# Another order of all engines' work in a convolution, attention and experts kernel, with the opening's loads and warm-up matmuls moved

## The chip, the cores and the metric

The kernel runs on 8 cores of one Trainium2 chip. Each core computes 4 of the 32 images by itself; nothing passes between cores. The time is the device time in microseconds of the slowest core. A run is compared with others by its median.

## The reference

Each image has 128 channels and 32 x 32 = 1024 places. It goes through attention over places with a group norm before it, then a cosine attention over tokens, then a layer of 8 experts of which each token uses 2. Cut to what matters:

```python
# image -> image: group norm, then attention over the 1024 places
h = group_norm(x, gn_w, gn_b).reshape(B, C, H * W)
q, k, v = split(einsum('oc,bcn->bon', qkv_w, h) + qkv_b)
attn = softmax(einsum('bcn,bcm->bnm', q, k) * C ** -0.5)
x = x + proj_w @ einsum('bcm,bnm->bcn', v, attn) + proj_b
# tokens: squared cosine scores
t = to_tokens(x)
n = layer_norm(t); xn = n / norm(n)
t = t + softmax((xn @ xn.T) ** 2) @ n
# experts: shared branch and the two best of eight
f = layer_norm(t)
shared = (silu(f @ shared_gate) * (f @ shared_up)) @ shared_down
combine = top-2 scores of softmax(f @ router), zero elsewhere
y[e] = (silu(f @ W_gate[e]) * (f @ W_up[e])) @ W_down[e]
t = t + shared + sum over e of combine[:, e] * y[e]
```

All tensors are float32.

## The kernel before

**Stages of one image.** `n` is the image, `t` one of 8 tiles of 128 places, `k` one of 2 halves of 512 places.

1. Group norm: `load_image`, VectorE's `channel_half` and `channel_sums`, TensorE's `group_means` (line 922), VectorE's `group_variance`, a power on GpSimd (`group_rstd`), `group_scale`, `group_shift`. ScalarE's `h_high` and VectorE's `h_exact` make the normed image in two parts, high and low, whose product of three matmuls stands for a float32 one.
2. `queries(n)` on TensorE, `query_hi` on ScalarE, `query_lo` on VectorE; `scores(n, t)` (lines 893 to 896), `row_max` on VectorE (1434), `exp0` on ScalarE (609).
3. For image 0 TensorE transposes the exponentials (`turn_weights`, 1002) and ScalarE copies them (`read_turned`). For the others VectorE transposes blocks of 32 (`transpose_blocks`, 1442) and `move_blocks(n, r, a)` shuffles them by DMA: four issues for a pair `r` of tiles and a quadrant `a`, 16 per pair, nearly all on SyncE's queue (374), some on ScalarE's (726). `attend(n, t)` (991) waits for its pair's landing.
4. `project_attended`, `add_attended` (with `skip`, the tokens with the shift row, made by `bias_tokens` on GpSimd, line 492), then the first layer norm and `cosine_tokens`; `turn_cosine`, `gram(n, t)` (1033 to 1041), `exp1` on ScalarE, `context_tile(n, t)` (1053), `add_context`.
5. Second layer norm: `ln2_variance`, a power on GpSimd (`ln2_powers`, 519), `normalise2` (1660), `turn_normed2` (1064), `normed2_hi`, `normed2_lo`, `route` (1075), `pick_experts` and `combine_picks` (to line 1582).
6. `turn_combine` (1094) and `read_combine`; the weights of the experts go out to a scratch tensor (`spread_store`) and come back spread over partitions (`spread_load`, 354 on SyncE and 711 on ScalarE, two issues each of 256 KB). `shared` and `expert(n, k, q)` (887 to 889) with a silu on ScalarE and `gated` on VectorE; `weigh(n, k, q)` multiplies by the spread weights, half `k = 0` on GpSimd (482), half `k = 1` on VectorE (1520); `down(n, k, q)` (1105, 1109) sums up, `write_result` and `store_result` end it.

**Buffers.** TensorE's results go into three slots of two banks each, given in turn. The list `USES` is the order in which they are given: each use waits until its slot's use three places earlier has been read. Two further banks, `total[k]`, collect sums in the order of the list `SUMS`. `load_tokens(n)` fills one of two buffers `imageT`; `load_image(n)` the one buffer `image`, once the image before is split (`h_done`). The experts' weights go first into a part of `e1` and are split by VectorE's `split_weight(0)` to `(3)`, of which the first waits for all ten of their loads.

**Order.** Each engine's program is a list of such calls, written out by hand: SyncE's behind line 376, GpSimd's behind 522, ScalarE's behind 728, TensorE's behind 1119, VectorE's behind 1735. Semaphores hold the data dependences, so an order changes when work is done and not what is computed. TensorE's list begins with 16 matmuls of an identity (`warm_up`, 1117), before the first group's means:

```python
warm_up(9)
warm_up(2)
warm_up(3)
warm_up(1)
warm_up(1)
group_means(0)
```

Of the kernel before, what the change touches and what calls it, by code (L numbers as in the profile page):

```python
# [17 lines left out]
K = N // CHUNK  # L18
# [18 lines left out]
    (("turned", 2), 0), (("turned", 3), 0), ("groups", 1), (("scores", 4), 0), (("scores", 5), 0),  # L37
# [5 lines left out]
    (("gram", 2), 0), ("attended", 1), (("scores", 5), 2), (("gram", 3), 0), (("gram", 4), 0), (("gram", 5), 0),  # L43
    ("groups", 3), (("scores", 6), 2), (("gram", 6), 0), (("scores", 7), 2), ("shift", 3), (("gram", 7), 0),
# [5 lines left out]
    (("gram", 6), 1), (("scores", 6), 3), (("gram", 7), 1), (("scores", 7), 3), ("cosine", 2), ("normed2", 1),  # L50
    ("router", 1), ("shared", 1), ("attended", 3), ("combine", 1), (("expert", 0, 0), 1), (("expert", 0, 1), 1),
    (("expert", 0, 2), 1), (("expert", 0, 3), 1), (("gram", 0), 2), (("expert", 1, 0), 1), (("expert", 1, 1), 1),
    (("gram", 1), 2), (("expert", 1, 2), 1), (("expert", 1, 3), 1), (("gram", 2), 2), (("gram", 3), 2),
    (("gram", 4), 2), (("gram", 5), 2), (("gram", 6), 2), (("gram", 7), 2), ("cosine", 3), (("gram", 0), 3),
    (("gram", 1), 3), (("gram", 2), 3), (("gram", 3), 3), (("gram", 4), 3), (("gram", 5), 3), ("normed2", 2),
    ("router", 2), (("gram", 6), 3), (("gram", 7), 3), ("shared", 2), (("expert", 0, 0), 2), ("combine", 2),
# [19 lines left out]
def build(nc, x, x_tokens, gn_w, gn_b, qkv_w, qkv_b, proj_w, proj_b, router, s_gate, s_up, s_down, w_gate, w_up, w_down,  # L76
          scratch, out):
    ctx = ExitStack()
    with ctx:
# [225 lines left out]
        def _(eng):  # L305
# [78 lines left out]
            move_blocks(1, 0, 1)  # L384
            move_blocks(1, 0, 0)
            move_blocks(1, 0, 3)
            move_blocks(1, 1, 0)
            move_blocks(1, 1, 2)
            move_blocks(1, 1, 1)
            move_blocks(1, 2, 3)  # L390
            move_blocks(1, 2, 2)
# [6 lines left out]
            move_blocks(2, 0, 2)  # L398
            load_tokens(2)
            move_blocks(2, 0, 1)  # L400
            move_blocks(2, 0, 3)
            move_blocks(2, 1, 0)
            move_blocks(2, 1, 2)
            move_blocks(2, 2, 1)
            move_blocks(2, 1, 3)
            move_blocks(2, 1, 1)
            move_blocks(2, 3, 0)
            move_blocks(2, 3, 3)
            move_blocks(2, 2, 2)
            move_blocks(2, 3, 1)  # L410
            move_blocks(2, 3, 2)
            spread_store(0)
# [1607 lines left out]
```

## Time and profile before

| | us |
|---|---|
| median of 3 runs | 352.38 (351.13 to 387.83) |
| the profiled execution, its own time | 354.9 |
| its span on the slowest core (core 1) | 353.2 |
| spans of all cores | 347.6 to 353.2 |

| engine | busy us | share of the span |
|---|---|---|
| TensorE matmul | 334.9 | 95% |
| TensorE weight load | 304.1 | 86% |
| VectorE | 233.6 | 66% |
| ScalarE | 171.8 | 49% |
| GpSimd | 59.2 | 17% |

The busy time of TensorE is a model of pipelined matmuls: one may begin while the one before it still drains, so a group's start to start is shorter than its duration. "Idle before" names the engine or DMA whose event released an instruction. The chain that ended last is 59% TensorE, 13% VectorE and 12% SyncE's queue. SPq and ACTq are the queues of DMA issues of SyncE and ScalarE: their duration is that of the issuing instruction, not of the transfer.

### The profile page before, as it was taken

How to read it: one execution, taken by the hardware profiler on the slowest of the kernel's cores; microseconds unless marked ns; L12 is line 12 of the kernel's file. 1: busy time of each engine (PE TensorE's matmuls, PEld its weight loads, DVE VectorE, ACT ScalarE, POOL GpSimd, SP SyncE). 2: the span in 40 equal slices, each digit the busy share in tenths (PEclk: the TensorE clock that was granted, in tenths of full speed). 3: DMA queues.
4: the chain of work that ended last, by engine and by line, in shares of the span. 5: the costliest groups of instructions: out<-in, count | busy, mean ns of one | idle time of the engine just before them, and what ended most of it. 6: DMA issues, size and time to landing. Idle time of an engine off the chain costs nothing.

```text
span 353.2 us, 6353 instructions; the slowest of 8 cores (347.6 to 353.2 us)
## 1 busy us (share of the span) xinstructions
PE 334.9 (95%) x2342; PEld 304.1 (86%) x2342; DVE 233.6 (66%) x610; ACT 171.8 (49%) x313; POOL 59.2 (17%) x56
## 2 busy tenths in 40 slices
PE   6699999899999999999999999989999999979996
PEld 6578989678899999987989998868999999768886
DVE  2685578898888885857745784733770734987544
ACT  2276852265675514336774323349864566233330
POOL 2102000350022320017300010032210100250050
PEclk9999999999999999999999999999999999998999
DMA  5620214543555142094135314192100000900191
GB/s 124 118 76 0 76 46 105 142 112 92 148 130 133 40 107 74 14 178 110 33 98 142 99 43 131 27 161 56 58 3 3 0 2 8 228 7 1 46 243 74
DMA packets 27631, 29.03 MB, mean 82 GB/s; under 512 B 7184, under 2 KB 20944, under 8 KB 27600
## 3 DMA queue, kind: packets, MB, share of 16 engines
q1 hardware_dynamic: 22912, 24.10, 28.0%
q10 hardware_dynamic: 4688, 4.53, 5.5%
q8 instruction: 18, 0.29, 0.4%
q14 instruction: 13, 0.11, 0.2%
HBM read 13.80 MB, written 2.23 MB: 45 GB/s over the span
## 4 chain that ended last, share of the span: by engine, by line
PE 59%; DVE 13%; SPq 12%; DMA 6%; issue 4%; ACT 2%; POOL 2%; ACTq 1%; DVEq 0%; POOLq 0%
PE total L1053 11%; PE total L991 10%; SPq L374 10%; PE total L1109 6%; DMA e0T<-combine_scratch 3%; PE slot L893 3%; PE slot L887 3%; PE slot L894 3%; PE slot L896 3%; PE slot L889 2%; PE slot L888 2%; DMA e0T<-blocks 2%; PE slot L1041 2%; DVE blocks L1442 2%; PE slot L1002 2%
## 5 line engine op out<-in xcount | busy, mean ns | idle before, releaser
L991 PE MATMUL total<-e0T,imageT 128*128 128x128 f32 x512 | 61.2, 276 | 3.2 <-DMA e0T<-blocks 3.2
L991 PEld LDWEIGHTS total<-e0T,imageT 128*128 128x128 f32 x512 | 59.0, 192 | 5.3 <-DMA e0T<-blocks 2.7
L1053 PE MATMUL total<-x,e 128*128 128x128 f32 x512 | 60.4, 275 | 0.0
L1053 PEld LDWEIGHTS total<-x,e 128*128 128x128 f32 x512 | 59.3, 192 | 0.8
L609 ACT ACTIVATE e<-slot,negmax 128x1024 f32<-128x1024 f32 x32 | 35.6, 1113 | 27.5 <-DVE negmax L1434 20.4
L1434 DVE TENSOR_REDUCE negmax<-slot 128x1 f32<-128x1024 f32 x32 | 38.8, 1216 | 15.0 <-PE slot L896 14.2
L1513 DVE TENSOR_TENSOR e0T<-silu,slot 128x512 f32<-128x512 f32 x32 | 21.7, 684 | 24.4 <-ACT silu L666 24.3
L666 ACT ACTIVATE silu<-slot 128x512 f32<-128x512 f32 x32 | 19.0, 598 | 33.6 <-PE slot L889 29.1
L482 POOL TENSOR_TENSOR e0T<-e0T 128x512 f32<-128x512 f32 x16 | 21.4, 1368 | 78.5 <-DMA e0T<-combine_scratch 78.5
L1109 PE MATMUL total<-routed_down,e0T 128*128 128x128 f32 x256 | 32.5, 281 | 0.9 <-POOL e0T L482 0.9
L1109 PEld LDWEIGHTS total<-routed_down,e0T 128*128 128x128 f32 x256 | 31.0, 196 | 1.7 <-POOL e0T L482 1.5
L1442 DVE STREAM_TRANSPOSE blocks<-e 128x1024 f32<-128x1024 f32 x24 | 29.3, 1232 | 3.6 <-DMA e0T<-blocks 2.3
L893 PE MATMUL slot<-h_hi,u_hi 128*128 128x512 f32 x64 | 26.9, 420 | 1.6 <-DVE u_lo L1393 1.4
L894 PE MATMUL slot<-h_lo,u_hi 128*128 128x512 f32 x64 | 25.1, 393 | 0.0
L640 ACT ACTIVATE e<-slot 128x1024 f32<-128x1024 f32 (+3 forms) x32 | 22.4, 700 | 5.0 <-PE slot L1037 5.0
L642 ACT ACTIVATE e<-e 128x1024 f32<-128x1024 f32 (+3 forms) x32 | 23.6, 738 | 0.9
L638 ACT ACTIVATE e<-slot 128x256 f32<-128x256 f32 (+2 forms) x24 | 14.2, 593 | 19.9 <-PE slot L1041 15.2
L519 POOL TENSOR_TENSOR ln_rstd<-ln_base,exponents 128x8 f32<-128x8 f32 x4 | 6.6, 1640 | 86.4 <-DVE ln_base L1713 86.4
L512 POOL TENSOR_TENSOR ln_pow<-ln_base,exponents 128x16 f32<-128x16 f32 x4 | 11.6, 2908 | 54.3 <-DVE ln_base L1682 54.3
L1520 DVE TENSOR_TENSOR e0T<-e0T 128x512 f32<-128x512 f32 x16 | 14.0, 886 | 10.0 <-DMA e0T<-combine_scratch 9.6
L896 PE MATMUL slot<-h_hi,u_lo 128*128 128x512 f32 x64 | 19.8, 391 | 0.0
L893 PEld LDWEIGHTS slot<-h_hi,u_hi 128*128 128x128 f32 x64 | 12.1, 188 | 4.9 <-DVE u_lo L1393 1.9
(209 smaller groups left out, 623.5 us busy)
## 6 DMA issues: line engine op xcount, KB each, us to landing
e0T<-blocks SPq DMA_DIRECT2D x160, 64.0 KB, 2.0
e0T<-combine_scratch SPq DMA_DIRECT2D x24, 256.0 KB, 6.8
image<-in_x SPq DMA_DIRECT2D x8, 256.0 KB, 4.3
imageT<-in_x_tokens SPq DMA_DIRECT2D x4, 512.0 KB, 6.2
e0T<-blocks ACTq DMA_DIRECT2D x32, 64.0 KB, 2.2
out<-tokens SPq DMA_DIRECT2D x8, 256.0 KB, 2.6
e0T<-combine_scratch ACTq DMA_DIRECT2D x8, 256.0 KB, 7.3
e<-in_L_ffn_W_gate SPq DMA_DIRECT2D x1, 256.0 KB, 6.7
```

Source lines behind the costliest of these rows:

```text
L374: eng.dma_start(by_quad[32 * c:32 * c + 32, r, :, a, :], blocks[32 * a:32 * a + 32, pair % 2, c])\
L609: eng.activation(e0[:, t % 2, :], whole(slot), ACT.Exp, bias=negmax[:, t:t + 1], accum_out=den[:, t:t + 1]).then_inc(slot_read[slot], 1)
L640: eng.activation(e1[:, t, own], whole(slot)[:, own], ACT.Square).then_inc(slot_read[slot], 1)
L642: eng.activation(e1[:, t, own], e1[:, t, own], ACT.Exp, accum_out=e1_rows[:, n % 2, 0, t:t + 1])\
L893: eng.matmul(slots[slot][:, k, :], a_hi, b_hi[:, cols(k)], start=True, stop=False)
L894: eng.matmul(slots[slot][:, k, :], a_hi, b_lo[:, cols(k)], start=False, stop=False)
L896: last = eng.matmul(slots[slot][:, k, :], a_lo, b_hi[:, cols(k)], start=False, stop=True)
L991: last = eng.matmul(total[k][:, tile(j)].rearrange("p (a j) -> p a j", a=QUADS), imageT[n % 2][:, m, :], exps[:, m], start=(m == 0), stop= ...
L1053: last = eng.matmul(total[k][:, tile(j)], e1[:, t, tile(i)], x1[n % 2][:, t, :], start=(t == 0 and j == 0), stop=(t == T - 1 and j == TK - ...
L1109: last = eng.matmul(total[k][:, tile(j)], hidden[:, q, tile(k * TK + j)], routed_down[:, q, :], start=False, stop=(q == Q - 1 and j == TK ...
L1434: eng.tensor_reduce(negmax[:, t:t + 1], whole(slot), AX.X, ALU.max, negate=True).then_inc(max_done, 1)
L1442: eng.transpose(blocks[:, pair % 2, :, half, :].rearrange("p c (m j) -> p m c j", j=32), e0[:, t % 2, :].rearrange("p (m c i) -> p m c i", ...
```

## The change

The same calls stand in another order on all five engines, with `USES` rewritten to the new order of TensorE. One wait is new: `load_tokens(0)` waits until the first image's second half has landed. The number of warm-up matmuls falls from 16 to 13, and they stand in three places. Cut to the places where the order differs most:

```diff
 # load_tokens, SyncE
+                if n == 0:
+                    eng.wait_ge(image_loaded[K - 1], 16)
 # SyncE
             load_image(0)
             load_group()
-            load_experts()
             load_image(1)
             load_tokens(0)
+            load_experts()
+            load_tokens(1)
             load_image(2)
-            load_tokens(1)
...
+            move_blocks(1, 3, 2)
             move_blocks(1, 3, 3)
             move_blocks(1, 3, 0)
             load_image(3)
-            move_blocks(1, 3, 2)
...
+            load_tokens(3)
             spread_store(0)
             spread_load(0, 0, 0)
-            load_tokens(3)
             spread_load(0, 1, 0)
...
             store_result(0, 0)
+            move_blocks(3, 1, 1)
+            move_blocks(3, 2, 3)
+            move_blocks(3, 1, 2)
             move_blocks(3, 1, 0)
             move_blocks(3, 2, 2)
-            move_blocks(3, 1, 2)
-            move_blocks(3, 2, 3)
+            store_result(0, 1)
 # GpSimd
             ln2_powers(0)
-            weigh(0, 0, 0)
             bias_tokens(3)
-            for i in range(1, 4):
+            for i in range(0, 4):
                 weigh(0, 0, i)
 # ScalarE
-            exp0(0, 4)
-            exp0(0, 5)
+            for i in range(4, 7):
+                exp0(0, i)
+            h_high(1, 0, 1)
+            read_turned(4)
+            read_turned(5)
             scale_values(1)
-            exp0(0, 6)
-            read_turned(4)
-            h_high(1, 0, 1)
-            read_turned(5)
             exp0(0, 7)
             query_hi(1)
...
             gate_silu(1, 0, 2)
             spread_load(1, 1, 0)
+            spread_load(1, 1, 1)
             gate_silu(1, 0, 3)
-            spread_load(1, 1, 1)
             gate_silu(1, 1, 0)
...
-            read_combine(2)
             shared_gate_silu(2)
             gate_silu(2, 0, 0)
+            read_combine(2)
 # TensorE
             warm_up(9)
-            warm_up(2)
-            warm_up(3)
-            warm_up(1)
-            warm_up(1)
             group_means(0)
             fold_queries()
+            warm_up(2)
+            warm_up(1)
             first_fold()
+            warm_up(1)
             first_shift()
...
             expert(1, 1, 0)
-            expert(1, 1, 1)
             down(1, 0, 0)
             gram(2, 1)
+            expert(1, 1, 1)
...
-            for i in range(0, 4):
-                expert(2, 1, i)
+            expert(2, 1, 0)
+            expert(2, 1, 1)
             down(2, 0, 0)
+            expert(2, 1, 2)
+            expert(2, 1, 3)
             turn_normed2(3)
 # VectorE
+            pad_shared()
             channel_half(0, 0)
...
-            pad_shared()
             first_shift_read()
...
-            split_weight(0)
...
             h_exact(1)
+            split_weight(0)
             row_max(0, 7)
...
             gated(0, 1, 0)
+            gated(0, 1, 1)
+            weigh(0, 1, 0)
             ln1_stats_half(2, 0)
-            gated(0, 1, 1)
+            ln1_stats_half(2, 1)
             gated(0, 1, 2)
-            weigh(0, 1, 0)
-            ln1_stats_half(2, 1)
             weigh(0, 1, 1)
+            gated(0, 1, 3)
             row_max(3, 0)
-            gated(0, 1, 3)
...
             gated(2, 1, 1)
-            weigh(2, 1, 0)
             normalise2(3)
-            weigh(2, 1, 1)
             gated(2, 1, 2)
             normed2_lo(3)
             gated(2, 1, 3)
+            weigh(2, 1, 0)
+            logits_less_max(3)
+            weigh(2, 1, 1)
+            write_result(2, 0)
             weigh(2, 1, 2)
-            logits_less_max(3)
-            write_result(2, 0)
             weigh(2, 1, 3)
             pick_experts(3)
```

## Rows read from the trace of the kernel before

**Rows 1.** View of cores: span, mean granted TensorE clock of a core.
```profile
core 1: 353.2 us, clock 0.994
```

**Rows 2.** Waits of TensorE: total us, times, longest.
```profile
PE total L1109 <- POOL e0T L482: 0.9, 2, 0.5
```

**Rows 3.** Timeline, opening: start, us, engine, line, operation [idle before <-releaser].
```profile
3.27 4.21 PE L1117 MATMUL total<-ident 128*128 128x128 f32 x18 [3.27 <-POOL group_mean L474]
7.02 0.16 DVE L1613 SCALAR_TENSOR_TENSOR gn_sums<-gn_sums,gn_msqs 128x1 f32<-128x1 f32 x1
9.13 0.28 PE L922 MATMUL slot<-gn_sums,group_mean 128*128 128x2 f32 x2
11.65 0.49 PE L929 MATMUL slot<-first_diagonal,qk_turned 128*128 128x128 f32 x2 [1.35 <-DVE first_scale L1370]
13.33 0.91 DVE L1349 MEMSET shared_hidden<- 64x1024 f32 x1 [0.16 <-issue]
14.72 1.05 ACT L595 ACTIVATE u_hi<-slot,first_bias 128x256 fp32r<-128x256 f32 x2 [2.18 <-DVE first_bias L1385]
15.77 0.50 PE L893 MATMUL slot<-h_hi,u_hi 128*128 128x512 f32 x1 [1.45 <-DVE u_lo L1393]
```

**Rows 4.** Stretches of core 5: us, PE, PEld, DVE, ACT, POOL, clock, DMA.
```profile
10.00:20.00 10.00, 7.88 (x28) 6.02 (x29) 5.82 (x18) 3.31 (x8) 0.28 (x1) 0.66 0.52 136
```

**Rows 5.** Timeline, SyncE's issues in the opening.
```profile
12.88 0.92 SPq L334 DMA_DIRECT2D image<-in_x  x2
```

**Rows 6.** Timeline, TensorE, image 0 to image 1.
```profile
44.03 1.04 PE L1002 MATMUL slot<-ident,e 128*128 128x128 f32 x8
```

**Rows 7.** Timeline around the load of image 3.
```profile
85.88 2.63 SPq L334 DMA_DIRECT2D image<-in_x  x2
93.27 3.84 PE L991 MATMUL total<-e0T,imageT 128*128 128x128 f32 x32 [0.59 <-DMA e0T<-blocks]
```

**Rows 8.** Timeline, combine stage of image 0.
```profile
159.78 2.38 POOL L492 TENSOR_TENSOR skip<-imageT,shift_rows 128x1024 f32<-128x1024 f32 x1 [1.49 <-DMA imageT<-in_x_tokens]
160.57 0.48 PE L893 MATMUL slot<-h_hi,u_hi 128*128 128x512 f32 x1
161.46 1.25 DVE L1520 TENSOR_TENSOR e0T<-e0T 128x512 f32<-128x512 f32 x1 [3.84 <-DMA e0T<-combine_scratch]
```

**Rows 9.** Timeline, combine stage of image 1.
```profile
229.92 3.65 ACTq L711 DMA_DIRECT2D e0T<-combine_scratch  x2
235.27 0.50 PE L887 MATMUL slot<-x_hi,gate_hi 128*128 128x512 f32 x1 [1.36 <-DVE e0T L1513]
235.66 1.29 POOL L482 TENSOR_TENSOR e0T<-e0T 128x512 f32<-128x512 f32 x1 [26.43 <-DMA e0T<-combine_scratch]
```

**Rows 10.** Timeline, L1660 for image 1, then the end of image 2.
```profile
209.27 2.14 DVE L1660 TENSOR_SCALAR normed<-tokens,ln_negmean,ln_rstd 128x128 f32<-128x128 f32 x8
...
308.69 5.45 POOL L482 TENSOR_TENSOR e0T<-e0T 128x512 f32<-128x512 f32 x4
310.53 1.25 DVE L1520 TENSOR_TENSOR e0T<-e0T 128x512 f32<-128x512 f32 x1
311.71 4.05 DVE L1660 TENSOR_SCALAR normed<-tokens,ln_negmean,ln_rstd 128x128 f32<-128x128 f32 x8
315.81 1.09 PE L1064 MATMUL slot<-ident,normed 128*128 128x128 f32 x8 [1.96 <-DVE normed L1660]
327.47 0.28 DVE L1582 TENSOR_TENSOR combine<-probs,picked 128x64 f32<-128x64 f32 x1
329.56 0.27 PE L1094 MATMUL slot<-ident,combine 128*128 128x128 f32 x1
```

**Rows 11.** Stretches of core 1: columns as in rows 4.
```profile
320.00:330.00 10.00, 10.00 (x69) 9.68 (x69) 7.18 (x23) 2.63 (x4) 0.00 (x0) 0.83 0.01 2
```

**Rows 12.** Timeline of core 6: last L1064 and L1094.
```profile
311.93 1.09 PE L1064 MATMUL slot<-ident,normed 128*128 128x128 f32 x8 [1.97 <-DVE normed L1660]
324.05 0.27 PE L1094 MATMUL slot<-ident,combine 128*128 128x128 f32 x1
```

More of the change, by code:

```diff
@@ L756, in _ @@
             exp0(1, 0)
+            exp0(1, 1)
             read_attended(0, 0)
-            exp0(1, 1)
             exp0(1, 2)
@@ L809, in _ @@
             exp1(1, 0)
-            exp0(3, 0)
-            exp0(3, 1)
+            for i in range(0, 3):
+                exp0(3, i)
             exp1(1, 1)
-            exp0(3, 2)
             exp0(3, 3)
-            for i in range(2, 5):
+            for i in range(2, 6):
                 exp1(1, i)
             exp0(3, 4)
-            exp1(1, 5)
             exp0(3, 5)
@@ L849, in _ @@
             cosine_hi(3, 0)
+            cosine_hi(3, 1)
             exp1(2, 7)
-            cosine_hi(3, 1)
-            for i in range(0, 5):
+            for i in range(0, 4):
                 exp1(3, i)
             normed2_hi(2)
+            exp1(3, 4)
             exp1(3, 5)
@@ L865, in _ @@
             gate_silu(2, 0, 3)
-            for i in range(0, 4):
+            for i in range(0, 3):
                 gate_silu(2, 1, i)
             normed2_hi(3)
+            gate_silu(2, 1, 3)
             logit_exps(3)
@@ L1150, in _ @@
             queries(1)
+            attend(0, 3)
             project_shift(1)
             turn_weights(6)
-            attend(0, 3)
             turn_weights(7)
-            for i in range(0, 4):
+            for i in range(0, 3):
                 scores(1, i)
-            for i in range(4, 7):
-                attend(0, i)
+            attend(0, 4)
+            scores(1, 3)
+            attend(0, 5)
+            attend(0, 6)
             project_attended(0, 0)
@@ L1212, in _ @@
             route(0)
-            attend(2, 5)
             shared(0)
-            attend(2, 6)
-            attend(2, 7)
+            for i in range(5, 8):
+                attend(2, i)
             turn_combine(0)
             project_attended(2, 0)
+            expert(0, 0, 0)
             project_attended(2, 1)
-            for i in range(0, 4):
+            for i in range(1, 4):
                 expert(0, 0, i)
@@ L1226, in _ @@
             down(0, 0, 0)
-            scores(3, 0)
-            scores(3, 1)
+            for i in range(0, 3):
+                scores(3, i)
+            gram(1, 1)
             down(0, 0, 1)
+            scores(3, 3)
             down(0, 0, 2)
-            scores(3, 2)
-            gram(1, 1)
-            scores(3, 3)
             down(0, 0, 3)
@@ L1272, in _ @@
             expert(1, 1, 0)
-            expert(1, 1, 1)
             down(1, 0, 0)
             gram(2, 1)
+            expert(1, 1, 1)
+            down(1, 0, 1)
+            gram(2, 2)
+            down(1, 0, 2)
             expert(1, 1, 2)
-            for i in range(1, 4):
-                down(1, 0, i)
             expert(1, 1, 3)
-            gram(2, 2)
+            down(1, 0, 3)
             down(1, 1, 0)
@@ L1334, in _ @@
                 expert(3, 0, i)
-            for i in range(0, 4):
-                expert(3, 1, i)
-            for i in range(0, 3):
-                down(3, 0, i)
-            down(3, 1, 0)
-            down(3, 0, 3)
-            for i in range(1, 4):
+            for i in range(0, 3):
+                expert(3, 1, i)
+            down(3, 0, 0)
+            expert(3, 1, 3)
+            for i in range(1, 4):
+                down(3, 0, i)
+            for i in range(0, 4):
                 down(3, 1, i)
@@ L1976, in _ @@
             gated(3, 0, 0)
-            gated(3, 0, 1)
             write_result(2, 1)
-            gated(3, 0, 2)
-            gated(3, 0, 3)
+            for i in range(1, 4):
+                gated(3, 0, i)
             gated(3, 1, 0)
@@ L1983, in _ @@
             weigh(3, 1, 0)
+            weigh(3, 1, 1)
             gated(3, 1, 2)
+            write_result(3, 0)
             gated(3, 1, 3)
-            for i in range(1, 4):
-                weigh(3, 1, i)
-            write_result(3, 0)
+            weigh(3, 1, 2)
+            weigh(3, 1, 3)
             write_result(3, 1)
```

211 lines of the change are left out of this document (103 added, 108 removed).

## The prediction

> **What bounds the kernel now.** I read the page first: the TensorE line of busy times, then the slices. TensorE is busy for 334.9 of 353.2 us, and the list of matmuls does not change but for the warm-ups, so a new order can win only idle time of TensorE, warm-up matmuls and stretches at the lower clock. The view of cores says whose time counts: the slowest of eight [rows 1]. In the view of waits, filtered to TensorE, the column to look at is the releaser [rows 2]. The timeline gives the places: the opening [rows 3], small stalls in the middle [rows 6 to 9], and one lull near the end [rows 10], followed by a stretch at a lower granted clock [rows 11]. Elsewhere TensorE starts one matmul behind the other, and an instruction that comes a microsecond earlier on another engine is worth nothing there.
>
> **Opening, TensorE.** Before, 16 warm-up matmuls (32 passes) stand ahead of `group_means(0)`, which starts at 9.13, although its input is ready at 7.02 + 0.16 = 7.18 [rows 3]. Now 9 stand there: 18 passes, which are over at 3.27 + 4.21 = 7.48, and matmuls overlap by some 0.2, so group means start at 7.3: -1.8. Four others (eight passes, 4.21 / 18 = 0.23 each at most) lie around `fold_queries` and `first_fold`, where TensorE had waited 1.35 for the group's scale: between 0 and +0.5, and I take 0, since six of the passes, 1.4 at most, lie in that wait.
>
> **Opening, VectorE.** `pad_shared` (its larger memset took 0.91, to 14.24) stood in front of the read of the shift, which released ScalarE's first `u_hi` at 14.72 [rows 3]. It moves to the front, where VectorE waits for the image. With the smaller memset before it that is -1.0 (0 if the first queries on TensorE are what ends last then). The first scores (15.77) come near 13.
>
> **Opening, queue.** The experts' weights were issued by SyncE ahead of image 1, whose turn came at 12.88 [rows 5]. Behind image 1 and tokens 0 their ten microseconds of issuing lie at about 10 to 21. Their reader `split_weight(0)` moves behind `h_exact(1)`, which leads up to the queries of image 1 and the transposes at 44.03 [rows 6]. Image 1 comes some 4 us earlier and nobody waited for it. I take 0; if the weights landed after `h_exact(1)`, VectorE's next row maximum would be late, us for us.
>
> **Clock.** Fewer warm-ups could cost more than they free. On core 5 the granted clock is 0.66 over 10 to 20 us [rows 4]: part of it at 1.2 GHz, after TensorE had idled between small matmuls; 0.34 of 10 us is a price of 3.4. In the new order both idle stretches of the opening (1.35 and 1.45 on core 1, [rows 3]) shrink to about 0.5. I take 0 and keep +3.4 as the bound. The Trainium skill (TensorE: Matmul & The Clock Gate, Part 1) says that the engine falls back to the lower clock after idling, and that warming up is a matter of time and not of a number of matmuls. By that rule the three matmuls dropped matter only by the time that they filled; with a fall here the opening would come to -2.8 + 3.4 = +0.6.
>
> **Image 0 to image 1.** ScalarE now makes `h_high(1)` before it copies the later transposed tiles, and `exp0(0,7)` and `query_hi(1)` come behind more copies. `turn_weights(7)`, at 44.03, reuses the slot that VectorE's `query_lo(1)` frees, and it had no room [rows 6]. Between 0 and +1; I take +0.5.
>
> **Image 3's load.** SyncE issued it ahead of `move_blocks(1,3,2)` and needed 2.63 for it; TensorE then waited 0.59 for the last blocks [rows 7]. Now it stands behind the moves: -0.6.
>
> **Combine stage, image 0.** Tokens 3 were issued between the spread loads; GpSimd waited for them, added them from 159.78 for 2.38 and only then weighed on [rows 8]. Now they are issued and added earlier, and TensorE's two waits for `weigh`, 0.9 together, go [rows 2]. Against it, VectorE's `weigh(0,1,0)` moves in front of `gated(0,1,2)`. Before, it waited for its rows until 161.46, 3.84 us, so from 157.62 [rows 8]. `gated(0,1,2)` frees the slot of `scores(3,0)`, wanted at 160.57, and behind that matmul group wait a row maximum, an exponential and the shuffle. With 0.5 MB of tokens out of the way (they landed at 159.8) I expect the rows some 3 us earlier, at 158.5; then 0.7 for the multiply, 1.7 for statistics and 0.7 for `gated` end at about 161.7: a stall of 1.2. Together +0.3. Bounds: -0.9 (rows early), and +3.6 (rows at 161.46, `gated` done at about 165.1, a stall of 4.5).
>
> **Shuffles.** `move_blocks` are permuted, mostly inside a pair; their number per pair is the same and SyncE's issuing too. I take 0, within the wait of 0.6 that such a landing costs now [rows 7], either way.
>
> **Combine stage, image 1.** ScalarE's queue issues spread loads between the experts' silus. One pair took 3.65, and TensorE's `expert(1,1,0)` waited 1.36 until 235.27 [rows 9]. Now the next pair too is issued before `gate_silu(1,0,3)`, and `down(1,0,0)` stands ahead of `expert(1,1,0)`, though its `weigh` on GpSimd ran only from 235.66 to 236.95 [rows 9]. TensorE would wait for that instead: about 2.2 in place of 1.36, +0.8 on a core whose ring is full. Where it isn't, this costs 0.
>
> **The end.** `weigh(2,1,0)` leaves the place before `normalise2(3)`, which can start at 310.53 instead of 311.71; TensorE's wait for it was 1.96 [rows 10]. -1.1. `normalise2(3)` took 4.05 beside four multiplies of GpSimd (5.45 / 4 = 1.36 each), 2.14 elsewhere [rows 10]; I keep 4.05. Bounds: 2.14, where the whole wait goes (-1.96), and 2.14 + 3 * 1.36 = 6.2 (+1.0). The Trainium skill (SBUF — State Buffer, SBUF: two separate sides) says that VectorE and GpSimd hold a shared pair of ports as a lock, for a whole instruction. By that rule an earlier start into the same four multiplies can meet one more of them, which would turn -1.1 into about +0.2. `read_combine(2)` now stands behind two silus, so its spread loads go out later; the weighs on GpSimd stand behind `ln2_powers(3)` until 308.69 [rows 10], and a stall at `down(2,0,0)` would be exchanged for the one at `turn_normed2(3)`: 0.
>
> **Clock at the end.** After the lull the granted clock is 0.83 over 320 to 330 [rows 11]. From `turn_normed2(3)` to `turn_combine(3)` core 1 needs 329.56 - 315.81 = 13.75, core 6, at the full clock, 324.05 - 311.93 = 12.12 [rows 10, 12]: the fall costs 1.6. A lull of 0.9 instead of 2 may avoid it; I take half, -0.8. Where it is avoided, `combine` (ready at 327.75, and now with two multiplies more before it, 1.3) becomes what TensorE waits for, by up to 1.0.
>
> **Sum** for core 1: -1.8 - 1.0 + 0.5 - 0.6 + 0.3 + 0.8 - 1.1 - 0.8 = -3.7. Its span of 353.2 becomes 349.5, and with the 1.7 around it the execution's 354.9 becomes 351.2. The median of the runs shown is 352.38, 2.5 below that execution. Cores without a full ring save the 0.8 too, -4.5; I go between, -4.1: **348.3 us**.
>
> **Rivals.**
> *All gains, no costs.* Rows early, no full ring, no late slot, the clock stays up: -1.8 - 1.0 - 0.6 - 0.9 - 1.1 - 1.6 = -7.0, of which `combine` takes back up to 1.0: 345.4 to 346.4. For it: core 6 shows no fall today.
> *Given back in the combine stages.* Both queues as slow as on core 1, the rows for `weigh(0,1,0)` at 160 (+1.5), the second pair on the full ring another 1.5: -4.1 + 3.0 = -1.1, 351.3. For it: the slowest core sets the time.
> *Slower.* `weigh(0,1,0)` ahead of `gated(0,1,2)`: if the rows land as late as before, TensorE stands 4.5, not 1.2 (+3.3), and a lull that long brings the lower clock, as at the end (+1.6) or as on core 5 (+3.4): 348.3 + 4.9 to 6.7 = 353.2 to 355. It decides against the change from rows at about 161 on. Against it: less data in the same queue, issued earlier.
> *The change does not do what it says.* TensorE waits for the image in place of the warm-ups, where the second half lands late: only the -1.0 of the opening is left, 350.1.
>
> **Numbers.** Forecast (346.5 to 350) 0.60; all gains 0.16; given back, or the opening lost (350 to 352.4), 0.17; the slower mechanism 0.05; surprises 0.02. A measurement of this kernel can tell about 2% from no change, so below 345.3 or above 359.4. Faster 0.12, within 0.85, slower 0.03. The range that leaves out 2 in 10 is 344.8 to 351.5.
>
> **What would show it.** Group means at 7.3 and first scores near 13 (at 15 the opening failed); no wait before the last attended matmuls of image 1; TensorE's wait before `scores(3,0)` and VectorE's before its first `weigh` (over 4 is the slower rival); TensorE's wait before the last `turn_normed2`, near 0.9, and the granted clock behind it, 1.00 or 0.83. The prediction is wrong if the middle, which I hold at one pace, gets a new wait of several microseconds, most likely on a shuffle whose move now stands behind the next pair's.

## The result and the profile after

The changed kernel takes 349.3 us, the median of five executions (348.5 to 350.4); the kernel before has 352.7 over four. On 8 cores an execution now and then shows a lower granted clock on one die and takes some per cent longer, like the 387.8 in the table before; such executions are left out of every figure here. The ratio is 0.991 with an interval of 0.989 to 0.9935. Run once more with the experiments it gave 0.990 (0.986 to 0.993). So it is 3.1 to 3.7 us faster, less than the 2% that counts as a difference here. The forecast was 348.3. The profiled execution took 348.8, with spans of 343.0 to 347.0 on the eight cores, where before had 347.6 to 353.2:

```profile
core 1: 347.0 us, clock 0.995
core 2: 347.0 us, clock 0.995
core 7: 343.2 us, clock 0.995
```

Each execution also gives the span of every core. As a mean over cores and executions it falls from 349.2 (executions of the kernel before beside the experiments) to 345.0, 4.2 us; the mean of the slowest core falls from 351.4 to 347.6. I use these two below, since most experiments move the one more than the other.

**The waits of TensorE**, core 1 (who waits, for whom: us, times, longest), against [rows 2]:

```profile
PE total L1108 <- POOL e0T L484: 2.2, 3, 1.3
PE slot L921 <- DVE gn_sums L1615: 1.2, 1, 1.2
PE total L990 <- DMA e0T<-blocks: 1.2, 2, 0.9
PE slot L1032 <- ACT e L610: 0.4, 1, 0.4
PE slot L886 <- DVE tokens L1464: 0.4, 1, 0.4
```

The 1.96 before the last `turn_normed2` and the 1.36 before an expert [rows 9, 10] are gone. What is new is a wait of group means for the image (line 921), one of `gram` for a slot that `exp0` on ScalarE frees (line 1032), one of an expert for `add_attended` on VectorE (line 886, near 222), and, mostly at the end, of `down` for GpSimd (three waits, 1.26 the longest). The wait near 222 is 0.4 on all eight cores. It stands in place of one for a shuffle's landing near 217, which was 0.24 to 0.76 on all eight cores before and is gone. It comes in every kernel below that has the warm-ups' edit, and on at most one core of those that have not.

**Opening**, timeline of core 2, where the image is early, then of core 1, where it is late, against [rows 3]:

```profile
1.21 0.91 DVE L1351 MEMSET shared_hidden<- 64x1024 f32 x1 [0.16 <-issue]
7.03 0.16 DVE L1615 SCALAR_TENSOR_TENSOR gn_sums<-gn_sums,gn_msqs 128x1 f32<-128x1 f32 x1
7.25 0.38 PE L921 MATMUL slot<-gn_sums,group_mean 128*128 128x2 f32 x2
9.87 0.49 PE L928 MATMUL slot<-first_diagonal,qk_turned 128*128 128x128 f32 x2 [0.68 <-DVE first_scale L1372]
12.94 0.51 PE L892 MATMUL slot<-h_hi,u_hi 128*128 128x512 f32 x1 [0.39 <-DVE u_lo L1395]
...
8.27 0.16 DVE L1615 SCALAR_TENSOR_TENSOR gn_sums<-gn_sums,gn_msqs 128x1 f32<-128x1 f32 x1
8.48 0.38 PE L921 MATMUL slot<-gn_sums,group_mean 128*128 128x2 f32 x2 [1.23 <-DVE gn_sums L1615]
14.16 0.50 PE L892 MATMUL slot<-h_hi,u_hi 128*128 128x512 f32 x1 [0.40 <-DVE u_lo L1395]
```

VectorE's memset for `pad_shared` now runs at 1.21, before the image. On core 2 group means start at 7.25 and the first scores at 12.94, as forecast (7.3, near 13). On core 1 the sums over the image are ready at 8.27 + 0.16 and TensorE stands for 1.23. Such a wait (0.2 to 1.5) is on four of the eight cores. First scores come at 13.7 as a mean over the cores, where before had 15.9: -2.2. (The expectations below were written with 13.6 and 2.3.)

**Shuffle and combine stages**, timeline of core 1, against [rows 5, 7 to 9]:

```profile
10.13 0.80 SPq L336 DMA_DIRECT2D image<-in_x  x2
90.79 1.39 PE L990 MATMUL total<-e0T,imageT 128*128 128x128 f32 x11
...
146.71 2.40 POOL L494 TENSOR_TENSOR skip<-imageT,shift_rows 128x1024 f32<-128x1024 f32 x1 [19.38 <-DVE tokens L1464]
154.82 0.81 DVE L1522 TENSOR_TENSOR e0T<-e0T 128x512 f32<-128x512 f32 x1 [1.00 <-DMA e0T<-combine_scratch]
158.18 0.48 PE L892 MATMUL slot<-h_hi,u_hi 128*128 128x512 f32 x1
...
225.78 4.42 ACTq L712 DMA_DIRECT2D e0T<-combine_scratch  x4
230.24 1.09 ACT L667 ACTIVATE silu<-slot 128x512 f32<-128x512 f32 x2 [3.97 <-issue]
231.04 1.16 PE L1108 MATMUL total<-routed_down,e0T 128*128 128x128 f32 x8 [0.37 <-POOL e0T L484]
```

Image 1 is issued at 10.13 instead of 12.88. The last attended matmuls of image 1 (from 90.79) wait for nothing. GpSimd adds tokens 3 at 146.71, long before its multiplies. VectorE's wait for its first rows of weights is 1.00, not 3.84, and `scores(3,0)` starts at 158.18 without a wait. In image 1's combine stage ScalarE issues two spread loads (four transfers) in one stretch of 4.42 and its next silu comes 3.97 late, yet TensorE waits only 0.37.

**End**, timeline of core 2, against [rows 10]:

```profile
302.34 1.64 POOL L521 TENSOR_TENSOR ln_rstd<-ln_base,exponents 128x8 f32<-128x8 f32 x1 [25.25 <-DVE ln_base L1715]
303.94 2.52 POOL L484 TENSOR_TENSOR e0T<-e0T 128x512 f32<-128x512 f32 x2
306.15 2.20 DVE L1662 TENSOR_SCALAR normed<-tokens,ln_negmean,ln_rstd 128x128 f32<-128x128 f32 x8
309.30 1.04 PE L1063 MATMUL slot<-ident,normed 128*128 128x128 f32 x8
309.68 2.52 POOL L484 TENSOR_TENSOR e0T<-e0T 128x512 f32<-128x512 f32 x2 [3.21 <-DMA e0T<-combine_scratch]
312.71 0.28 PE L1074 MATMUL slot<-router_parts,x_hi 128*128 128x16 f32 x1 [0.54 <-DVE x_lo L1496]
```

Two stretches of core 1 (columns as in rows 4), against [rows 11]:

```profile
310.00:320.00 10.00, 8.73 (x57) 8.35 (x57) 7.69 (x18) 3.59 (x5) 2.50 (x2) 0.83 0.00 1
320.00:330.00 10.00, 10.00 (x58) 8.59 (x57) 6.42 (x14) 3.82 (x7) 0.00 (x0) 1.00 0.08 26
```

`normalise2(3)` takes 2.20 instead of 4.05, and all but its first 0.3 lies where GpSimd waits for rows, 306.46 to 309.68. TensorE's `turn_normed2` starts at once, on all eight cores. The granted clock still falls, 0.83 over 310 to 320 on core 1.

**Where it went, by stages.** Starts of marker matmuls on TensorE, mean over the eight cores of the profiled execution (each stage holds the same matmuls in both kernels, but for the warm-ups):

| marker | before | after | difference |
|---|---|---|---|
| first scores | 15.9 | 13.7 | -2.2 |
| `project_attended(0)` | 56.2 | 54.0 | -2.2 |
| `turn_cosine(0)` | 73.7 | 70.6 | -3.0 |
| `turn_normed2(0)` | 131.7 | 129.5 | -2.1 |
| `turn_normed2(1)` | 209.8 | 207.7 | -2.1 |
| `turn_combine(1)` | 222.7 | 219.9 | -2.9 |
| `turn_normed2(2)` | 280.5 | 277.8 | -2.6 |
| `turn_normed2(3)` | 313.2 | 307.8 | -5.4 |
| end of TensorE | 346.8 | 341.9 | -5.0 |

(The differences are taken before rounding.)

So there are two gains, the opening and the end of image 2, and the middle gives and takes under 1 us at a time. The stage up to the last `turn_normed2` is 2.8 shorter, more than the 1.96 and 0.25 of idle time that went; behind it 0.5 is given back, to new waits for GpSimd and for `combine`. This profiled execution of before was 0.8 slow as a mean over the cores (350.0, all executions 349.2), so the last difference overstates.

### The profile page after: what moved, and what is told of

Same layout as the page of the kernel before. It is cut to its first block, busy times and chain, and to the rows that moved or that the text cites. A ratio compares the mean times of both kernels' runs of the same rounds, so it can differ in the third digit from the quotient of the medians.

```text
span 347.0 us, 6339 instructions; the slowest of 8 cores (343.0 to 347.0 us)
## 1 busy us (share of the span) xinstructions
PE 333.8 (96%) x2336; PEld 303.2 (87%) x2336; DVE 230.8 (66%) x610; ACT 169.4 (49%) x311; POOL 58.5 (17%) x56
## 4 chain that ended last, share of the span: by engine, by line
PE 65%; DVE 12%; SPq 9%; issue 5%; DMA 5%; ACT 2%; POOL 2%; ACTq 0%; DVEq 0%; POOLq 0%
PE total L1052 13%; PE total L990 11%; PE total L1108 8%; SPq L376 8%; PE slot L892 3%; PE slot L886 3%; PE slot L893 3%; PE slot L895 3%; PE slot L888 3%; PE slot L887 3%; PE slot L1040 2%; DVE blocks L1444 2%; DMA e0T<-combine_scratch 2%; PE slot L1032 2%; PE slot L1033 2%
## 5 line engine op out<-in xcount | busy, mean ns | idle before, releaser
L484 POOL TENSOR_TENSOR e0T<-e0T 128x512 f32<-128x512 f32 x16 | 20.6, 1313 | 54.3 <-DMA e0T<-combine_scratch 54.3
L494 POOL TENSOR_TENSOR skip<-imageT,shift_rows 128x1024 f32<-128x1024 f32 x4 | 9.6, 2393 | 57.2 <-DVE tokens L1464 42.2
L1522 DVE TENSOR_TENSOR e0T<-e0T 128x512 f32<-128x512 f32 x16 | 11.6, 742 | 8.5 <-DMA e0T<-combine_scratch 8.4
```

## The experiments

Each kernel was compared with the kernel before on the same chip. The table has the ratio with its interval, the mean span over cores and executions, and the mean of the slowest core (before: 349.2 and 351.4, beside `late_parts`, `early_end` and `end_one_move` 350.9).

| kernel | what of the change is in it | ratio | mean core | slowest |
|---|---|---|---|---|
| open_warm | warm-ups | 1.001 (0.9985 to 1.003) | 349.0 | 351.5 |
| open_pad | `pad_shared` first | 0.9975 (0.995 to 1.000) | 348.4 | 350.4 |
| open_both | opening: both | 1.000 (0.998 to 1.003) | 348.2 | 351.3 |
| after_oldopen | all but the opening | 1.000 (0.998 to 1.002) | 348.6 | 351.3 |
| end_only | end | 0.993 (0.991 to 0.996) | 346.8 | 349.0 |
| open_end | opening and end | 0.996 (0.993 to 0.998) | 345.7 | 349.9 |
| after_oldend | all but the end | 0.999 (0.997 to 1.0005) | 348.2 | 350.8 |
| early_end | opening, early part, end | 0.995 (0.992 to 0.998) | 346.2 | 349.3 |
| late_parts | opening, combine stages, end | 0.991 (0.989 to 0.993) | 345.6 | 348.2 |
| after_again | all | 0.990 (0.986 to 0.993) | 344.9 | 347.7 |
| end_one_move | one call | 0.997 (0.995 to 0.999) | 348.0 | 350.1 |
| late_parts_2 | late_parts, one call moved | 0.995 (0.993 to 0.9975) | 347.0 | 349.8 |

### The opening alone

Three kernels take the opening apart. The warm-ups' edit, and the edit of `pad_shared` (VectorE):

```diff
 warm_up(9)
-warm_up(2)
-warm_up(3)
-warm_up(1)
-warm_up(1)
 group_means(0)
 fold_queries()
+warm_up(2)
+warm_up(1)
 first_fold()
+warm_up(1)
...
+pad_shared()
 channel_half(0, 0)
 first_image_lo(0)
...
 first_fold_lo()
-pad_shared()
 first_shift_read()
```

> The kernel before with two edits of the opening alone: 9 warm-ups ahead of group means and four more around the folds (12 of 16 are left), and pad_shared at VectorE's start. Theory (what the opening wins reaches the end, since TensorE has hardly any idle time behind it): group means near 7.3, first scores near 13.1 on cores whose image is early, 2.3 us earlier as a mean over the cores (before 15.9, changed kernel 13.6), and the whole is 2.3 shorter, a ratio of 0.993. Rival (absorbed): the moves between the cores don't come earlier, so TensorE's two waits for blocks near 64 and 72 us (1.1 and 1.1 as a mean before) grow by what the opening won, and the ratio is 0.998 or more.

(The moves named there pass between the partitions of one core; nothing passes between cores.)

> The kernel before with the warm-ups' edit alone; pad_shared keeps its place between first_fold_lo and the read of the shift. Theory: group means start near 7.3 instead of 9.1 on core 1 and the first scores come 1.8 us earlier where the image is on time (15.9 to 14.1), ratio 0.995. Rival (the image is the limit): TensorE waits for the sums over the image on half of the cores by up to 1.5 us, and the mean of the first scores moves by 1.2 or less. Second rival (clock): more than one core shows the lower clock between 10 and 20 us, where before one of eight did.

> The kernel before with pad_shared alone moved to VectorE's start. Theory: TensorE's wait for u_lo (1.45) shrinks by the two memsets, 1.0, first scores near 14.9 instead of 15.9, ratio 0.997. Rival: TensorE's queries are bound elsewhere and nothing moves, ratio 1.000.

Measured: each does in the opening what was expected. In `open_both` first scores come near 13.1 on cores with an early image, in `open_pad` TensorE's wait for `u_lo` is 0.38 on all cores, and in `open_warm` half of the cores wait for the image (0.6 to 1.1), as its first rival says. But the time does not follow: ratio 1.000 with both. The mean core gains 1.0 us and the slowest nothing. The stated way of losing it is not borne out: the waits near 61 and 69 do not grow (means 0.7 and 1.0). The profiled execution of `open_both` was the fastest of its kernel, 350.8, so it can't show all that the typical one loses. It shows one place, and it is not among the theories. On four of its cores VectorE's `normed1_half(2,0)`, near 225 us, takes 2.1 to 3.1 in place of 1.1, and on the two with 3.1 (cores 0 and 3) TensorE then waits 0.9 for `gated`. In the kernel before it does so on one core (2.16) and TensorE does not wait. We come back to it with the combine stages. Most of what gets lost belongs to the warm-ups: by themselves they bring first scores 1.0 earlier as a mean (15.9 to 14.9) and the mean span 0.2, where `pad_shared` brings 1.5 and 0.8. More than one cold core in the opening was not seen either: one of eight in each of `open_warm` and `open_both`, as in the kernel before.

### All but the opening

The same two edits undone in the changed kernel.

> The changed kernel with these two edits of the opening undone (16 warm-ups ahead of group means, pad_shared in its old place); the queue's order and all that follows stay changed. Theory (the parts add up): what is left is the rest of the change. By the terms of the prediction that is -4.1 + 2.8 = -1.3 us, a ratio of 0.996; by the measured 0.991 and a share of the opening of 2.3 us it is 0.998. Rival (the opening's gain is absorbed): the ratio stays at 0.991 to 0.993, since the gain lies in the end stage. First scores near 15.9, the wait before the last turn_normed2 absent as in the changed kernel.

Measured: 1.000. With the opening alone at 1.000 too, the two parts would sum up to 1.000, and the whole is at 0.990 to 0.991. The parts do not add up, and the difference of 0.009 is well outside the intervals. As a mean over the cores all but the opening is worth -0.7, the opening alone -1.0, the whole -4.2. The profile of this kernel has a wait near 203 us on six of eight cores, which the others don't have, but for one core of `after_oldend` (core 5 here):

```profile
205.02 7.38 PE L990 MATMUL total<-e0T,imageT 128*128 128x128 f32 x64 [1.01 <-issue]
221.29 3.84 PE L990 MATMUL total<-e0T,imageT 128*128 128x128 f32 x32 [0.61 <-DMA e0T<-blocks]
```

"issue" is time for which the profile shows no releaser; its cause stays open. Against `end_only` (346.8), which has only the end, the changed middle here costs 1.8. The stages show 1.1 of it between `turn_cosine(0)` and `turn_normed2(0)` (58.9 against 57.8) and 0.9 from there to `turn_normed2(1)` (78.6 against 77.7), the stretch of the wait above.

### The end

TensorE from behind `turn_normed2(2)`, VectorE from behind `combine_picks(2)`, ScalarE from `logit_exps(2)`. The core of it:

```diff
 VectorE
 gated(2, 1, 0)
 gated(2, 1, 1)
-weigh(2, 1, 0)
 normalise2(3)
-weigh(2, 1, 1)
 gated(2, 1, 2)
 normed2_lo(3)
 gated(2, 1, 3)
+weigh(2, 1, 0)
...
 ScalarE
-read_combine(2)
 shared_gate_silu(2)
 gate_silu(2, 0, 0)
+read_combine(2)
```

> The changed kernel once more, beside the others of this group on one chip, so that sums and differences can be taken. Expected: a ratio of 0.991, a mean over the cores' spans of about 345.0 (before 349.2) and a slowest core of 347.6 (before 351.4).

> The kernel before with the change's end alone: TensorE from behind turn_normed2(2), VectorE from behind combine_picks(2), ScalarE from logit_exps(2). Theory (the end works by itself): TensorE's waits of 1.96 before the last turn_normed2 and 0.25 before an expert go and up to 0.5 before the last turn_combine comes: 1.8 us less on every core, a ratio of 0.995, and normalise2(3) takes 2.2 instead of 4.05. Rival (it needs the tokens of the middle, which the changed kernel has earlier): the wait before the last turn_normed2 stays over 1 us, ratio 0.999. With the opening worth 0.0 and all but the opening worth 0.0, a third reading is that the middle loses what the end wins; then the end alone is worth 0.995 and the middle costs as much.

> The kernel before with the opening's two edits and the end's edits, middle and queues as before. If the parts add up: the opening's 0.0 to -1.0 us and the end's -1.8, a ratio of 0.993 to 0.995, and the changed kernel's 0.991 needs its middle. Rival (opening and end are the whole): the ratio is 0.991 or lower, and the middle's many moves are worth nothing together.

> The changed kernel with the end's edits undone, opening and middle changed. Theory (the end works by itself): the waits of 1.96 and 0.25 are back, 1.8 to 2.2 us more than the changed kernel, a ratio of 0.996. If the opening's gain survives only through the changed middle, this kernel is still faster than before by 2 us (0.994 to 0.996), while the opening in the kernel before was worth 1.000; if the middle costs 1.2 us by itself, it comes out at 0.999 or more.

Measured: the end works by itself, 0.993, and more than expected (0.995). The wait of 1.96 is gone on every core and `normalise2(3)` takes 2.2. Without the end the rest of the change is worth 0.999. Opening and end together give 0.996 where the whole gives 0.990: the rival "opening and end are the whole" falls, and the changed middle is needed. As a mean over the cores opening and end do add up (349.2 - 1.0 - 2.4 = 345.8, measured 345.7), and it is the slowest core that does not follow: the spans of `open_end` scatter by 2.4 us (standard deviation) where before has 1.5 and the changed kernel 1.8.

### One call at the end

```diff
 VectorE
-weigh(2, 1, 0)
 normalise2(3)
+weigh(2, 1, 0)
 weigh(2, 1, 1)
```

> The kernel before with one call moved: VectorE's weigh(2,1,0) behind normalise2(3). The prediction's term: normalise2(3) starts 1.2 us earlier, still takes 4.05 beside GpSimd's four multiplies, TensorE's wait before the last turn_normed2 shrinks from 1.96 to about 0.8; ratio 0.997. The Trainium skill (SBUF — State Buffer, SBUF: two separate sides) speaks of a shared pair of ports held as a lock; by that rule the earlier start meets one more multiply. Rival from it: normalise2(3) takes 5.4 and the wait stays near 2. Second reading, from the end alone (wait gone, 2.2 us for normalise2(3)): it is this move that does all of it, and the wait is 0. Third: the wait is gone there since ScalarE's later read_combine(2) holds GpSimd's second pair of multiplies back, which this kernel leaves as it was.

Measured: ratio 0.997 (0.995 to 0.999), and TensorE's wait is 1.24 to 1.45 over the cores instead of 1.96. The call starts earlier as expected, but it takes longer. Timeline of core 2 of this kernel:

```profile
304.05 5.05 POOL L482 TENSOR_TENSOR e0T<-e0T 128x512 f32<-128x512 f32 x4
305.29 0.69 DVE L1513 TENSOR_TENSOR e0T<-silu,slot 128x512 f32<-128x512 f32 x1 [0.78 <-ACT silu L666]
305.89 4.57 DVE L1660 TENSOR_SCALAR normed<-tokens,ln_negmean,ln_rstd 128x128 f32<-128x128 f32 x8
```

And core 2 of `end_only`:

```profile
304.91 2.52 POOL L482 TENSOR_TENSOR e0T<-e0T 128x512 f32<-128x512 f32 x2
307.13 2.18 DVE L1663 TENSOR_SCALAR normed<-tokens,ln_negmean,ln_rstd 128x128 f32<-128x128 f32 x8
309.89 2.52 POOL L482 TENSOR_TENSOR e0T<-e0T 128x512 f32<-128x512 f32 x2 [2.46 <-DMA e0T<-combine_scratch]
```

In the first, `normalise2(3)` runs from 305.89 beside GpSimd's multiplies (304.05 to 309.10) and takes 4.57; the matching start in the kernel before, 1.2 later, gave 4.05 [rows 10]. In the second GpSimd has made two multiplies by 307.43 and waits for the rows of the other two until 309.89; the call takes 2.18. So the gain is that the call falls into GpSimd's gap, and the third reading is nearest: the one move is not enough. (The later `read_combine(2)` was not run by itself, so its share is read from the traces.) What comes late is not an issue on ScalarE's own queue: SyncE stores the weights of the experts (line 343) 0.7 after `turn_combine(2)` before and 2.2 with the end's edits, as means, because `read_combine(2)` stands behind two silus. The rows come so much later, while the layer norm of image 3 is about 1 us earlier. The time fell by more than the wait did: 1.1 on the mean core for 0.65 of wait. In 58 in 100 of this kernel's spans the mean clock is 0.998 or more, before in 10.

### Early part, combine stages

`late_parts` has the opening, and then the change from image 0's combine stage on; `early_end` has the opening, the change before that stage (loads' order, `load_image(3)` behind the moves, images 0 to 2), and the end.

> The kernel before with the opening's two edits and all of the change from image 0's combine stage on (TensorE from turn_normed2(0), VectorE from combine_picks(0), ScalarE from logit_exps(0), GpSimd from ln2_powers(0), SyncE from the tokens 3 and the spread loads); the loads' order and the orders of images 0 to 2 before that stay as before. With opening and end alone the mean over the cores is 345.7 and the slowest 349.9; the changed kernel has 344.9 and 347.7. Theory (the combine stages carry the middle's worth): TensorE's waits of down for GpSimd near 163 and of expert for VectorE near 230 (up to 1.8 and 1.9 on single cores with opening and end alone) are gone, the slowest core is at 347.5 or less, ratio 0.990 or lower; if the early part of the change costs 0.8 between 71 and 130 us, as the milestones say, this kernel even beats the changed one, 346.9 for the slowest core, 0.988. Rival (the loads' order and the early part carry it): ratio 0.995, as with opening and end alone.

> The complement: the changed kernel up to image 0's combine stage (opening, loads' order, load_image(3) behind the moves, orders of images 0 to 2), the combine stages of images 0 and 1 as before, and the change's end. Theory: the waits near 163 and 230 are there again and the early part costs 0.8: mean over the cores 346.3, slowest core 350, ratio 0.996. Rival (the early part carries the middle's worth): the slowest core is near 347.7, ratio 0.990 to 0.991.

Measured: 0.991 with the combine stages, 0.995 with the early part, 0.996 with neither. So the combine stages carry the middle's worth, and the rival falls. The theory's figures are not quite reached: the slowest core is at 348.2 and not at 347.5 or less, and `late_parts` does not beat the changed kernel. And the worth is in the slowest core alone: against `open_end` it falls from 349.9 to 348.2, while the mean core stays (345.7 and 345.6). The early part costs time in its own stage: from `turn_cosine(0)` to `turn_normed2(0)` the nine profiled kernels with the old early part need 57.8 to 58.2 (means over the cores), the five with the new one 58.6 to 58.9. Among the new waits there are some for ScalarE (0.52 at 82.6 on core 0, 0.78 at 119.8 on core 2 of the changed kernel).

The traces show a stall that the combine stages remove. Timeline of `open_end`, core 7, near 225 us:

```profile
224.84 4.16 DVE L1662 TENSOR_SCALAR x<-tokens,ln_negmean,ln_pow 128x128 f32<-128x128 f32 x4
225.14 3.77 POOL L482 TENSOR_TENSOR e0T<-e0T 128x512 f32<-128x512 f32 x3 [22.04 <-DMA e0T<-combine_scratch]
228.91 1.27 DVE L1515 TENSOR_TENSOR e0T<-silu,slot 128x512 f32<-128x512 f32 x2
229.64 0.50 PE L888 MATMUL slot<-x_hi,gate_hi 128*128 128x512 f32 x1 [1.94 <-DVE e0T L1515]
```

The same place in the changed kernel, core 7:

```profile
224.56 0.69 DVE L1515 TENSOR_TENSOR e0T<-silu,slot 128x512 f32<-128x512 f32 x1 [0.75 <-ACT silu L667]
225.75 2.54 POOL L484 TENSOR_TENSOR e0T<-e0T 128x512 f32<-128x512 f32 x2 [22.32 <-DMA e0T<-combine_scratch]
227.57 0.69 DVE L1515 TENSOR_TENSOR e0T<-silu,slot 128x512 f32<-128x512 f32 x1 [2.32 <-ACT silu L667]
```

`normed1_half(2,0)` (`x<-tokens`, four instructions) takes 4.16 beside GpSimd's multiplies, 1.1 elsewhere; the next `gated` is late and TensorE stands for 1.94. The durations of this call at this place come in steps: 1.1, 2.1, 3.1, 4.2, one step of 1.0 for each multiply of 1.26 that it meets. It is over 2 us on one core of eight before, four in `open_both` and in `open_warm`, six in `open_end`, four in `early_end`, two in `end_only` and in `end_one_move`, one in `open_pad`, and on none in the kernels with the changed combine stages. There it stands behind `weigh(1,1,0)`, which waits for rows that land later. Whether GpSimd's rows land before its place is passed depends on the core's lead, so it looks as if a kernel that gains in the opening meets it more often. This is a reading of 14 traces. The move of this one call alone was not run, and whether it explains all of what the opening loses stays open. Nor were the loads' order and `load_image(3)` tried by themselves.

### A version meant to beat both

In `late_parts` all cores had a new wait near 143 us, since two calls of 1.1 each now stood together ahead of `shared_gated(0)`:

```profile
138.73 2.14 DVE L1659 TENSOR_SCALAR x<-tokens,ln_negmean,ln_pow 128x128 f32<-128x128 f32 x8
140.90 1.22 DVE L1506 TENSOR_TENSOR shared_hidden<-shared_silu,slot 64x1024 f32<-64x1024 f32 x1
142.18 0.50 PE L885 MATMUL slot<-x_hi,gate_hi 128*128 128x512 f32 x1 [0.93 <-DVE shared_hidden L1506]
```

So one of them went back to its place before:

```diff
 combine_picks(0)
 normed1_half(1, 0)
-normed1_half(1, 1)
 shared_gated(0)
 add_attended(2, 0)
 add_attended(2, 1)
+normed1_half(1, 1)
```

> The opening's two edits and the late parts once more, with VectorE's normed1_half(1,1) moved back behind add_attended(2,1), its place in the kernel before. In the run before it stood ahead of shared_gated(0), and TensorE waited 0.92 for shared_hidden near 143 us on all eight cores. Theory: this wait goes and the rest stays, mean over the cores 344.7 and slowest core 347.3, a ratio of 0.988, so that the changed kernel's early part (loads' order, load_image(3) behind the moves, orders of images 0 to 2) is worth nothing or less: 0.991 and 0.990 were measured with it. Rival (the early part is worth 0.6 us, as the means 345.6 and 344.9 would say): the saved wait comes back as another, ratio 0.991.

Measured: 0.995, so this is worse than `late_parts` by 0.004, and theory and rival both missed. The wait of 0.92 is gone and one of 2.08 has come on all eight cores:

```profile
144.62 3.22 DVE L1659 TENSOR_SCALAR x<-tokens,ln_negmean,ln_pow 128x128 f32<-128x128 f32 x4
144.87 2.38 POOL L492 TENSOR_TENSOR skip<-imageT,shift_rows 128x1024 f32<-128x1024 f32 x1 [19.77 <-DVE tokens L1461]
148.49 0.50 PE L885 MATMUL slot<-x_hi,gate_hi 128*128 128x512 f32 x1 [2.08 <-DVE e0T L1512]
```

The call of 1.1 now takes 3.22 beside GpSimd's `bias_tokens(3)` (2.38, in its new place), and on four of the eight cores the wait is followed by a fall of the clock (on core 0 it is 0.69 over 148 to 152). It is the same clash a third time. No version was found that beats the changed kernel.

## Why the prediction was right, and where it was not

The time was right within 1.0 us and within its range. That is in part luck: the sum reached it with terms that were too small and too large by as much, and by a step from one core to the time that the runs don't bear out.

- **Opening** (-2.8). Right in the stage where the image is early. As a mean it is -2.2, since four cores wait for the image; the rival "TensorE waits for the image" is half true. That a microsecond won here comes out at the end was the assumption behind the sum, and it failed: alone it is worth 1.0 on the mean core and nothing on the slowest, while on top of the rest it is worth about 3.6 on both (348.6 to 344.9, 351.3 to 347.7).
- **Queue in the opening** (0). Right: nothing waited for it. Image 1 was issued 2.8 earlier, not some 4.
- **Clock in the opening** (0, bound +3.4). Right for the two profiles: the stretch at 1.2 GHz is on one core in both (core 4 after, 0.66 over 10 to 20). Whether fewer warm-ups make it more frequent stays open: a clock below 1.00 over 8 to 20 is on 11 of 72 cores in the nine profiled executions with fewer ahead of group means, and on 3 of 40 in the five with 16.
- **Image 0 to image 1** (+0.5). Over-sized: from first scores to `project_attended(0)` it took 40.3 in both kernels.
- **Image 3's load** (-0.6). The wait of 0.59 was on core 1 alone of the eight, so the step is right for that core and 0 for the others. A term read from one core was put into a sum for all. The early part as a whole was put at -0.1 and costs 0.8 between `turn_cosine(0)` and `turn_normed2(0)` (58.8 against 58.0, means over the kernels with and without it), with new waits for ScalarE. That is a step that the prediction didn't have. (The 0.8 gained just before, up to `turn_cosine(0)`, is mostly shorter waits for blocks near 61 and 69, and `open_both`, without the early part, has 0.6 of it.)
- **Combine stage, image 0** (+0.3). The rows came earlier than I took them (VectorE started at 154.8 on core 1), and the stall before `scores(3,0)` was none on six cores, 0.3 and 1.24 on two. TensorE's waits for `weigh` there are gone, as said. From `turn_normed2(0)` to `turn_normed2(1)` it took 78.2 in both kernels.
- **Combine stage, image 1** (+0.8). The wrong sign. ScalarE stood for 3.97, and TensorE waited 0.37 in place of 1.36, though its multiply on GpSimd is the first of the half (229.72). The failing step is "TensorE would wait for that instead: about 2.2". It rests on a misreading: the wait at 235.27 was that of `expert(1,1,1)`, six matmuls behind `expert(1,1,0)`, and it is ahead of `expert(1,1,1)` that `down(1,0,0)` and `gram(2,1)` now stand. They fill the time in which VectorE frees its slot. The worth of this stage was elsewhere, in the place of `normed1_half(2,0)`.
- **The end** (-1.1). Under-sized: the whole 1.96 went, and 0.25 before an expert, and the stage is 2.8 shorter; 0.47 came before `turn_combine(3)` on three cores, as foreseen (up to 1.0). The step that failed is "I keep 4.05": the call falls into GpSimd's gap and takes 2.2. Nor is 1.36 the time of one multiply there: three of the four took 1.27 to 1.30, and the one that began under VectorE's own multiply took 1.73 (core 1 before). The one move alone was worth -0.65 (1.96 to 1.3), since the call took 4.5 to 4.7 there. The Trainium skill (SBUF — State Buffer, SBUF: two separate sides) says that the two engines hold their shared ports as a lock, by which I had +0.2 for this move. The trace agrees with the direction, a longer call from the earlier start, and has the size between the two. In the prediction this mechanism was a side remark, and it is the one that the largest gain hangs on. Behind `read_combine(2)` a stall of `down` was costed at an exchange, 0; in the profiled execution it is 1.26 at 311.38 on core 1 and 0.29 on core 4.
- **Clock at the end** (-0.8). The sign is right and the size is near. Spans with a mean clock of 0.998 or more are 10 in 100 before and about 40 in 100 after; in the kernel before they are 0.9 to 2.1 us shorter than those with one fall (four groups of runs), as the 1.6 of the working says. That gives about -0.5. The reason given, a shorter lull, fits the experiments: the share is 5 to 11 in 100 in all kernels with the old end and 28 to 58 in all with the new one or with its one moved call. It is a chance and no switch: in the two profiled executions six cores of eight fell before and five after, so that these two do not show the gain.
- **From core 1 to the time.** I costed core 1 and took the others alike. Core 1 gained 6.2 in the profile, where the sum had 3.7; the mean over executions gained 4.2, the time 3.1 to 3.7. The slowest of eight scatters by itself: it is 2.2 above the mean before and 2.6 to 2.8 after.

Of the rivals "all gains" was nearest in the profiled core 1, "the opening lost" in the time of the parts; "slower" never came up, as rows for VectorE's first multiply came at 154.8 and not near 161.

## What to carry to other kernels

Before you cost a moved VectorE call at its usual duration, look at what GpSimd runs beside it at the new place: here that one question stands behind the gain at the end, the failed last version, and, as far as the traces can show it, a part of what the opening lost. Do not sum parts of a reordering as if they were independent: two parts of this one are worth nothing each and 1% together, and a call that clashes in one arrangement runs free in the other. And where the slowest of eight cores counts, read a stall on every core before it becomes a term.

## What the runs showed of the hardware that was not expected

- VectorE's `TENSOR_SCALAR` over tokens of 128x128 (0.27 each) beside a GpSimd multiply of 1.26 is put off by about 1.0 for each multiply met; GpSimd itself loses little there (1.27 to 1.43 in place of 1.26). A GpSimd multiply that begins under a VectorE multiply of two operands in SBUF takes 1.73 (core 1 before, at 311.19). Beside `bias_tokens` (2.38) the `TENSOR_SCALAR`s are put off by 2.1. VectorE's own multiplies of 128x512 in SBUF take 1.25 beside GpSimd's in place of 0.68. `gated` of the same size, which reads a slot of TensorE's results, stays at 0.69.
- The granted clock of TensorE fell on a core with a wait of 0.54 (core 2 after) and did not on core 0 with 0.58, nor before on core 0 with 1.97 and 0.58. Over many executions the shorter wait still pays: kernels that wait 1.96 there have a mean clock of 0.998 or more in 5 to 11 of 100 spans, the one that waits 1.3 in 58, and those where that wait is gone in 28 to 50.
- With the same first load the sums over image 0 are ready at different times on the eight cores: with 9 warm-ups group means started at 7.24 to 8.67 in the changed kernel, and as late as 9.05 on core 0 of `open_end`, after a wait of 1.58. Fewer warm-ups help most on the cores whose image is early.
